# Layer norm, gate and last token reordered around a layer border, with 18 matmuls of unread result

### What is the reference?

```python
x = L0_attn_x
xn = _layernorm(x, axis=-1)
x = x + _L0_attn_ref(xn, ...) + _L0_ffn_ref(xn, ...)    # delta rule over time; top-1 of 8 experts
xn = _layernorm(x, axis=-1)
x = x + _L1_attn_ref(xn, ...) + _L1_ffn_ref(xn, ...)    # rmsnorm, short conv, long conv; top-2 gate

def step(S, inp):                                       # delta rule, one token
    q_t, k_t, v_t, b_t = inp
    pred = jnp.einsum('bhk,bhkv->bhv', k_t, S)
    S = S + b_t[..., None, None] * (k_t[..., None] * (v_t - pred)[..., None, :])
    o_t = jnp.einsum('bhk,bhkv->bhv', q_t, S)
    return (S, o_t)
o = o * jax.lax.rsqrt(jnp.mean(o * o, axis=-1, keepdims=True) + EPS) * w   # per head, then o @ Wo.T + bo

z = rmsnorm(u, pre_norm_w) @ in_proj_w.T                # layer 1, u = xn
x2, x1, v = jnp.split(short_conv(z), 3)
xv = x1 * v                                             # then a long convolution of xv
logits = jnp.einsum('bsd,ed->bse', hidden_states, gate_w) + gate_b         # layer 1, gate
```

### Which lines change?

- the last token's products with q move from POOL to VectorE, after its own last step (`last_outputs`);
- the chunk states are turned after expert tile 15, not 16 (`STATES_AT`), and the passes `inter(n)` each move one tile earlier; both halves of the head norm's means use bank 5;
- the first blocks' inversion comes after the sixth block's statistics, their normalisation after the last block's; ScalarE's two square roots of the other blocks move ahead;
- the gate's matmuls go into the loop over blocks, four at a time, with bank 7; `turn_gated` has one bank instead of two;
- `keep_busy` issues 2 + 4 + 4 + 8 matmuls of 512 columns, whose result nobody reads.

```diff
-STATES_AT = 16
+STATES_AT = 15
 (vector)
+            def last_outputs(hf):
+                dve.wait_ge(s(f"state_copied{hf}"), T)
+                dve.wait_ge(s("out_summed"), T - 2)
+                for n in range(2):
...
+                    last = v.tensor_tensor(out, half(state, hf)[:, :, n * HD:(n + 1) * HD, :],
+                                           q.unsqueeze(2).broadcast_to([P, H // 2, HD, HD]), ALU.mult)
+                last.then_inc(s("last_products"), 1)
+            last_outputs(LO)
+            last_outputs(HI)
...
-                elif n == 4:
+                elif n == 5:
                     dve.wait_ge(s("std_ready"), 4)
                     invert_std(first_tiles)
                     second_var(first_tiles)
-                elif n == 5:
-                    dve.wait_ge(s("std_ready"), 5)
-                    second_std(first_tiles)
-                    for m in range(FIRST):
-                        normalise(TURN_ORDER[m], tA, tG).then_inc(s("xn_ready"), 1)
             link(last)
             mean_var(middle_tiles)
+            dve.wait_ge(s("std_ready"), 5)
+            second_std(first_tiles)
+            for m in range(FIRST):
+                normalise(TURN_ORDER[m], tA, tG).then_inc(s("xn_ready"), 1)
 (scalar)
-            square_o(4)
             roots(0)
+            square_o(5)
             bias_out(NT - 1)
             gate_out(NT - 2)
-            square_o(5)
             gate_out(NT - 1)
...
             spread_taps(0)
+            root(some_tiles(rstd, False), some_tiles(var, False), eps5, (s("var_ready"), 6), s("std_ready"))
             act.wait_ge(s("wo0_done"), NS)
...
             for n in range(NS + 2):
+                if n == 2:
+                    root(some_tiles(rstd2, False), some_tiles(var, False), eps6, (s("var_ready"), 7), s("std_ready"))
...
-                if n == FIRST:
-                    root(some_tiles(rstd, False), some_tiles(var, False), eps5, (s("var_ready"), 6), s("std_ready"))
-                    root(some_tiles(rstd2, False), some_tiles(var, False), eps6, (s("var_ready"), 7), s("std_ready"))
 (tensor)
+            def keep_busy(bank, times):
+                for _ in range(times):
+                    t_.matmul(bank, lhsT=ident, rhs=fx[:, 0:SC], start=True, stop=True)
...
-                    pe.wait_ge(s("y0_gated"), 2 * NT)
                     mean(4)
                     mean(5)
                 elif n == 7:
                     mean(6)
+                if n == 6:
+                    pe.wait_ge(s("hid0_ready"), FS * NT)
+                    pe.wait_ge(s("y0_biased"), NT)
...
+            keep_busy(ps[1], 2)
             mean(NS - 1)
+            keep_busy(ps[1], 4)
             for n in range(4, NS):
                 spread(n)
+                keep_busy(ps[1], 1)
             pe.wait_ge(s("onT_ready"), NS)
             pe.wait_ge(s("oT_ready"), NS + 2)
+            pe.wait_ge(s("y0_gated"), 2 * NT)
...
                     if n == 0:
                         pe.wait_ge(s("x1_ready"), 4)
+                        keep_busy(ps[5][:], 8)
...
+                if 1 <= n <= NS:
+                    i = TURN_ORDER[n - 1]
+                    pe.wait_ge(s("xnT_ready"), NS + n)
+                    for t in range(i * ST, (i + 1) * ST):
+                        last = t_.matmul(ps[7][:, t * E1:(t + 1) * E1], lhsT=tC[:, t * P:(t + 1) * P], rhs=V["gateT"],
+                                         start=True, stop=True)
+                    if n == NS:
+                        last.then_inc(s("gate1_done"), 1)
                 if n >= GATED_AT:
                     turn_gated(n - GATED_AT)
-            pe.wait_ge(s("xnT_ready"), NS + NS)
-            gate_logits(0, T // 2)
-            turn_gated(NS - 4)
-            gate_logits(T // 2, T).then_inc(s("gate1_done"), 1)
-            for i in range(NS - 3, NS):
+            for i in range(NS + 2 - GATED_AT, NS):
                 turn_gated(i)
 (gpsimd: the products of the recurrence)
-            for t in range(T + 1):
+            for t in range(T):
                 if t >= 1:
                     outputs(t - 1, LO)
                     outputs(t - 1, HI)
```

More of the change, by code:

```diff
@@ L563, in _ @@
             spread_miss(T - 1, HI)
+            def last_outputs(hf):
+                dve.wait_ge(s(f"state_copied{hf}"), T)
+                dve.wait_ge(s("out_summed"), T - 2)
+                for n in range(2):
+                    out = by_k[(T - 1) % 2][:, :, n, hf * 64:(hf + 1) * 64].rearrange("p k (h j) -> p h j k", j=HD)
+                    q = qv[:, (T - 1) * 2 * P + hf * 64:(T - 1) * 2 * P + (hf + 1) * 64].rearrange("p (h k) -> p h k", k=HD)
+                    last = v.tensor_tensor(out, half(state, hf)[:, :, n * HD:(n + 1) * HD, :],
[3 more added lines that the diff above has]
+            last_outputs(HI)
             chain_prod = pred[:].rearrange("p (v k j) -> p v k j", v=HD // 2, k=HD)
@@ L727, in _ @@
             link(v.tensor_tensor(brt[:, 0:T * E1].rearrange("p (t e) -> p t e", e=E1),
-                                 ps[4][:, 0:T * E1].rearrange("p (t e) -> p t e", e=E1),
+                                 ps[7][:, 0:T * E1].rearrange("p (t e) -> p t e", e=E1),
                                  M["gateb_row"].unsqueeze(1).broadcast_to([P, T, E1]), ALU.add))
@@ L1004, in roots @@
                 act.wait_ge(s("o_meaned"), 4 * g + 4)
-                a.activation(tK[:, 3072 + g * SC:3072 + (g + 1) * SC], ps[5 - g][:], ACT.Sqrt,
+                a.activation(tK[:, 3072 + g * SC:3072 + (g + 1) * SC], ps[5][:], ACT.Sqrt,
                              bias=eps6).then_inc(s("oroot_ready"), 1)
@@ L1062, in take_xv @@
                 a.activation(xv_tm[:].rearrange("p (n t) -> p t n", t=T)[:, T - (i + 1) * ST:T - i * ST, :],
-                             ps[6 + i % 2].rearrange("p (t n) -> p t n", t=ST), ACT.Copy).then_inc(s("xv_ready"), 1)
+                             ps[6].rearrange("p (t n) -> p t n", t=ST), ACT.Copy).then_inc(s("xv_ready"), 1)
             for n in range(NS + 2):
+                if n == 2:
+                    root(some_tiles(rstd2, False), some_tiles(var, False), eps6, (s("var_ready"), 7), s("std_ready"))
                 if 1 <= n <= NS:
@@ L1081, in _ @@
                         act.wait_ge(s("enter_ready"), 1)
+                    elif n == FIRST:
+                        act.wait_ge(s("filters_ready"), 1)
                     a.activation(tC[:, i * SC:(i + 1) * SC], ps[4][:], ACT.Copy).then_inc(s("xnT_ready"), 1)
@@ L1281, in turn_out @@
             def turn_out(t):
-                for hf in (LO, HI):
-                    pe.wait_ge(s(f"q_product{hf}"), t + 1)
+                if t == T - 1:
+                    pe.wait_ge(s("last_products"), 2)
+                else:
+                    for hf in (LO, HI):
+                        pe.wait_ge(s(f"q_product{hf}"), t + 1)
                 if t == 0:
@@ L1415, in mean @@
                 k = 32 * (n % 4)
-                t_.matmul(ps[5 - n // 4][k:k + 32, :], lhsT=F["headmean"], rhs=o_sq[:, n * SC:(n + 1) * SC],
+                if n == 4:
+                    pe.wait_ge(s("oroot_ready"), 1)
+                t_.matmul(ps[5][k:k + 32, :], lhsT=F["headmean"], rhs=o_sq[:, n * SC:(n + 1) * SC],
                           start=True, stop=True).then_inc(s("o_meaned"), 1)
@@ L1467, in turn_gated @@
                 pe.wait_ge(s("gated_xv"), i + 1)
-                if i >= 2:
-                    pe.wait_ge(s("xv_ready"), i - 1)
+                if i >= 1:
+                    pe.wait_ge(s("xv_ready"), i)
                 for j in range(ST):
-                    last = t_.transpose(ps[6 + i % 2][:, (ST - 1 - j) * P:(ST - j) * P],
+                    last = t_.transpose(ps[6][:, (ST - 1 - j) * P:(ST - j) * P],
                                         v_acc[:, (i * ST + j) * P:(i * ST + j + 1) * P], ident)
```

### What does the profiler show before the change?

One profiled execution on the slowest core, in us unless ns is written; L12 is line 12 of the kernel. 1 busy time (PEld: TensorE's weight loads), 2 busy tenths in 40 slices (PEclk: granted clock), 3 DMA queues, 4 the chain that ended last, 5 costly groups with the idle time before them and its releaser, 6 DMA issues.

```text
span 804.7 us, 9617 instructions
## 1 busy us (share of the span) xinstructions
PE 727.0 (90%) x3328; PEld 475.1 (59%) x3328; DVE 506.1 (63%) x815; ACT 381.5 (47%) x665; POOL 420.9 (52%) x366
## 2 busy tenths in 40 slices
PE   2999999998999777799999976588999999998997
PEld 1646455555555344588899735247785556556665
DVE  7468999999999999079443648694875100011342
ACT  1453644353554423487745234464545564454331
POOL 1036699978899999845532375232046334554000
PEclk9999999999999999999999757696899999999999
DMA  8000002005000102955620121000000000000011
GB/s 336 1 0 1 0 2 105 0 1 172 14 21 17 61 20 77 244 164 172 189 84 1 40 123 28 0 1 1 1 1 1 0 1 1 0 1 1 27 39 40
DMA packets 25679, 40.00 MB, mean 50 GB/s; under 512 B 10840, under 2 KB 18904, under 8 KB 25184
## 3 DMA queue, kind: packets, MB, share of 16 engines
q1 hardware_dynamic: 23136, 35.16, 13.8%
q0 software_dynamic: 2496, 4.24, 1.6%
HBM read 31.45 MB, written 11.91 MB: 54 GB/s over the span
## 4 chain that ended last, share of the span: by engine, by line
PE 68%; DVE 18%; POOL 5%; issue 5%; ACT 3%; DMA 1%; DVEq 0%; POOLq 0%; ACTq 0%
PE ps L1208 7%; PE state L1277 6%; PE state L1355 5%; PE state L1365 5%; PE ps L1406 4%; POOL tI L1789 4%; DVE ps L535 4%; PE state L1612 3%; PE state L1606 3%; PE state L1619 3%; DVE tK L542 3%; PE ps L1628 3%; DVE tK L528 3%; PE state L1668 3%; PE ps L1659 3%
## 5 line engine op out<-in xcount | busy, mean ns | idle before, releaser
L1789 POOL TENSOR_TENSOR tI<-tJ,tDE 128x512 f32<-128x512 f32 x128 | 161.2, 1294 | 37.9 <-ACT tJ L925 37.3
L1277 PE MATMUL state<-tK,fx 128*128 128x512 f32 x256 | 127.6, 620 | 18.1 <-DVE tK L542 17.3
L925 ACT ACTIVATE tJ<-state 128x1024 f32<-128x1024 f32 x64 | 65.4, 1023 | 104.1 <-DVE tK L528 100.8
L1208 PE MATMUL ps<-tC,wt 128*128 128x512 f32 x192 | 95.0, 616 | 1.3 <-DVE tC L428 0.9
L1277 PEld LDWEIGHTS state<-tK,fx 128*128 128x128 f32 x256 | 45.6, 192 | 79.8 <-DVE tK L542 40.8
L528 DVE TENSOR_TENSOR tK<-state,tFG 128x1024 f32<-128x1024 f32 x62 | 75.2, 1214 | 6.7 <-PE state L1277 6.0
L535 DVE TENSOR_REDUCE ps<-tK 128x128 f32<-128x1024 f32 x64 | 78.3, 1224 | 1.1
L542 DVE TENSOR_TENSOR tK<-tFG,ps 128x1024 f32<-128x1024 f32 x64 | 77.7, 1214 | 1.1
L1290 PEld LDWEIGHTS ps<-fx,tI 128*128 128x128 f32 x512 | 57.4, 141 | 24.2 <-issue 23.9
L1880 POOL TENSOR_TENSOR tK<-tJ 128x512 f32<-128x512 f32 x28 | 34.6, 1268 | 62.0 <-PE ps L1628 54.4
L1290 PE MATMUL ps<-fx,tI 128*128 128x128 f32 x512 | 61.3, 273 | 6.0 <-POOL tI L1789 2.6
(11 more groups left out here) (276 smaller groups left out, 1448.5 us busy)
## 6 DMA issues: line engine op xcount, KB each, us to landing
tBH<-experts SPq DMA_DIRECT2D x12, 514.5 KB, 4.2
tDE<-experts SPq DMA_DIRECT2D x11, 514.5 KB, 4.4
xs<-blank SPq DMA_DIRECT2D x1, 2990.0 KB, 16.2
tBH<-xs SPq DMA_DIRECT2D x1, 2080.0 KB, 9.3
tA<-x SPq DMA_DIRECT2D x4, 512.0 KB, 6.7
tA<-x SPq DMA_DIRECT2D x1, 2048.0 KB, 7.5
tJ<-maps SPq DMA_DIRECT2D x2, 1024.0 KB, 10.1
tBH<-y SPq DMA_DIRECT2D x1, 2048.0 KB, 7.5
```

The lines of the kernel that those rows point to most:

```text
L925: a.activation(copies[t % 2][:, hf * HALF:(hf + 1) * HALF], state[:, hf * HALF:(hf + 1) * HALF], ACT.Copy).then_inc(s(f"state_copied{hf}"), 1)
L1208: last = t_.matmul(ps[5 + n if g < 2 else 5][:], lhsT=fold0[:, tap * 3 * P + n * P:tap * 3 * P + (n + 1) * P], rhs=tC[:, g * SC + tap * P: ...
L1277: last = t_.matmul(state[:, c:c + SC], lhsT=F["nident"], rhs=outer[:, c:c + SC], start=False, stop=True, skip_group_check=True)
L1789: last = g.tensor_tensor(out, half(copies[t % 2], hf)[:, :, n * HD:(n + 1) * HD, :], q.unsqueeze(2).broadcast_to([P, H // 2, HD, HD]), ALU ...
```

### How long did it take before?

| what | value |
|---|---|
| time, median of 3 runs | 805.07 us (804.16 to 807.06) |
| the profiled execution's own time; its span | 806.56 us; 804.7 us |
| busy: PE, DVE, POOL, ACT | 727.0, 506.1, 420.9, 381.5 us |
| chain that ended last, by engine | PE 68%, DVE 18%, POOL 5%, issue 5%, ACT 3% |
| granted clock, 440 to 450 us; 450 to 460; 460 to 480; 480 to 490; 490 to 500 | 1.00; 0.59; 0.50; 0.54; 0.98 |
| granted clock, 500 to 510; 530 to 550; 550 to 560; 560 to 570 | 0.51; 1.00; 0.54; 0.61 |
| PE busy, 470 to 480 us; 490 to 500; 510 to 520 | 5.33; 4.61; 4.01 of 10 us |
| PE busy, 620 to 804 us | 178.38 of 184 us |
| the last tile's experts' output sent by POOL; read back, first addition on POOL | 455.31 us; 466.80 us |
| reciprocal of the second half of the head norm, VectorE | 3.35 us at 473.94 |

### Faster or slower?

New time over old: 1.0036, so close to no change.

The changed kernel took 808.02 us, median of 14 runs (805.40 to 810.29); the kernel before, timed beside it, 804.84 us (801.98 to 807.06). The ratio is 1.0036, 95% interval 1.0023 to 1.0049: slower by 3.2 us (0.4%), where 792 us had been forecast.

The account below looks back on a forecast made before the run. The prediction took TensorE to bound most of the span, with the last wait elsewhere at the border of the layers. Summed by stage, 1 − 3 − 2 + 3 − 5 − 7 = −13 us gave 792 us, range 784 to 800.

Parts of the forecast that it names:

- "1 us lost": Last token and chunk states: expert stage starts 2.2 us earlier, but TensorE stalls 3 us for the states; net 1 us lost.
- Last token, 2.2 us gained: Last token: VectorE, idle there, has the products ready sooner than POOL, so the expert stage starts about 2.2 us earlier.
- Tail, 5 us gained: First layer's tail: reordered passes over the chunk states gain 3 us, the spreads after 2; filling matmuls run inside the reciprocal's wait.
- Late output, 3 us given back: First layer's tail: last expert output sent about 8 us later, delaying ScalarE's exponentials and first square root; 3 us lost.
- Border, 5 us gained: Border of the layers: ScalarE's second square root comes before it is needed, removing VectorE's 5.94 us wait; 5 us gained.
- Gate, 7 us gained: After POOL's last product: gate matmuls spread over the loop, so one transpose and one copy follow; 7 us gained.
- The forecast's own way to no gain: Later expert output and state stall hold the border over 10 us, clock low in transposes: 807 us; same 0.06, slower 0.04.

### Why was the prediction wrong?

**Main cause.** The change turns the chunk states one expert tile earlier, and that costs 8 us, more than everything else in the change gains. With that alone undone (states turned after tile 16, ScalarE's order to match) the kernel took 800.03 us, against 808.02 with the whole change and about 805 before. With the early turn TensorE waited 5.99 us for the states and then ran a stretch at a granted clock of 0.57 and 0.75. From the last token's transposes to the end of the last pass over the chunk states it needed 146.2 us, against 137.7 before and 138.6 with the later turn.

**The step that failed: "1 us lost" for the last token and the states.** The forecast set 2.2 us gained at the last token against a stall of 3 us for the states, and took it that these would come 1.5 us sooner together with the last token. They didn't. Their way starts at ScalarE's copies of the state, which don't depend on the moved products. From VectorE's last step of the recurrence to its copy of the returned states it was 77.2 us, and before 76.2; in the other runs it was 76.1 to 77.2, so the change did not shorten it, and the extra microsecond lies within the scatter of the runs. The wait can be added up: before, the copied states were ready 0.9 us ahead of TensorE; the tile given up took 3.9 us of that, the last token's gain 2.1, and the way was 1.0 longer, which makes 6.1. And the forecast put no price on the low clock behind a wait: the eight transposes took 1.97 us and not 1.09, and the tile that follows 3.75 us for eight records, where it takes 1.97. Up to the point at which both kernels have done five passes and the same tiles, 9.1 us were lost behind the last token, 7.0 with its gain counted, not 1.

**Last token, 2.2 us gained:** right in itself. The last transposes came 2.07 us sooner after VectorE's last step. But TensorE then stood waiting for the states: 1.00 and 2.11 us even in the two runs with the later turn, where before there was no wait.

**Tail, 5 us gained (3 in the passes over the chunk states, 2 in the spreads of the head norm):** wrong. The slow pass, the seventh, did speed up, from 5.78 to 3.63 us, but the expert work beside it slowed down, and 0.5 us was left. The spreads gained nothing: from the reciprocal's end to the first addition it took 10.0 us in both kernels. That the filling matmuls, whose result nobody reads, run inside the wait for the reciprocal holds for four of them. The two ahead of the last mean, which the forecast put at nothing, took 3.7 us at half clock while the mean's operand lay ready, and they are the 3.5 us by which the way from the last pass to the first addition grew. Without any of the 18 it is as short as before, 19.8 us.

**Late output, 3 us given back:** the lateness was there, on another way. The last expert output was sent at 467.9 and not 455.3 us, 12.6 us later and not 8, and POOL's additions began at 478.8, not 466.8; yet the first square root was not what waited. POOL's later products met the statistics on VectorE instead, and three operations of 0.2 us took 0.95 to 0.99: 2.4 us. With the output sent sooner they took 0.2 again, and the kernel 807.22 us.

**Border, 5 us gained:** in part. From the first addition to the normalisation of the fourth block it took 24.0 us after and 27.2 before; with the later turn, without the overlap with POOL, 21.7, so 5.5 us. Behind it the short convolutions gave some of it back, and 1.2 us remained at POOL's last product. VectorE waited there for ScalarE's starts, 2.5 us in all and 0.7 before; with the gate's part alone put into the old kernel it was 1.7, so most of this seems to come with the gate.

**Gate, 7 us gained:** nearly right. It was 5.8 us in the trace, since two transposes and two copies follow the product and not one of each; with this part alone put into the kernel before, it took 800.78 us against 805.39.

So only the gate's gain, about 4.6 us, shows in the time, and the early turn took more than that. The last token's part and the border's order gain in the trace, but the kernel that keeps them both and the gate's part, with the later turn, took 800.03 us and the gate alone 800.78, which the runs don't tell apart. What each would be worth alone was not tried. The filling matmuls are a minor matter too: without them the changed kernel took 806.88 us, and with the later turn 799.32 against 800.03, neither told apart. The forecast's own way to no gain, 807 us with the border held by over 10 us, came close: VectorE's first addition came 10.0 us later after its last step. But the later output had no part in that; the states and the two filling matmuls had.

### What carries over to other kernels?

When a change moves a consumer earlier, follow the producer's way back to its start and ask whether the same change moves that too; here the states' round trip through memory hung on copies that nothing had moved, and only 0.9 us of slack was left in it before a tile of 3.9 us was given up. Price a wait of TensorE with the slow stretch behind it. A matmul that fills a wait is free only if the next real operand is certain to come later than the filler ends, at the clock that the place has then.

### What did the runs show of the hardware?

- After 5.99 us without work TensorE's granted clock fell (0.57 and 0.75 in the two 5 us windows), and eight transposes took 1.97 us and not 1.09. Behind waits of 1.00 and 2.11 us, with the later turn, it stayed at 1.00 in the same two windows. The Trainium skill ("TensorE: Matmul & The Clock Gate", section "What's actually happening") says that the throttled state is the default and activity releases it; the trace agrees at this place. Not every fall follows a wait: after the change the clock was 0.50 from 465 to 475 us, with TensorE busy for all of it, and why it fell there no run shows.
- Small operations of VectorE between tiles in SBUF (128x16) took 0.95 to 0.99 us beside POOL's 128x512 products of about 1.0 us, and 0.17 to 0.19 alone. The additions of 128x512 with one operand in PSUM took 0.67 to 0.69 us with or without POOL beside them. The Trainium skill ("SBUF — State Buffer", section "Who interferes with whom") has VectorE operations with two SBUF inputs, or in a two-port mode, contend with POOL for one port pair, the loser blocked for the whole instruction; the trace agrees, each small operation with two inputs taking about one product's time. That the slow ones with a single tensor input were in a two-port mode no run shows.
- An fp32 matmul of 512 columns left two records. Eight in a row took 7.03 us at a granted clock of 1.00, 0.88 us each; two took 3.7 us at 0.50, 1.86 us each.
